# The low parts of the softmax maxima: from a round trip through DRAM to rows placed on chip

### What is the reference?

```python
x = x + attn_window(layernorm(x))     # each query sees 32 keys on either side
x = x + ((layernorm(x) @ CB.T) * (SCB / 127) + bias)
x = x + attn_causal(layernorm(x))     # q and k get a positional encoding
x = x + ((layernorm(x) @ CB.T) * (SCB / 127) + bias)
# attention: softmax(q k^T * scale) v, then a projection
```

### What was edited?

The three rows become twelve, one for each (part, head), and the low parts stay on chip. Row (part, head) of k holds ones in that head's block and zeros in the other three, from a constant that is loaded once for each of the three buffers, in place of memsets to one. TensorE turns the parts with four matmuls of 128 columns (one for each tile of 128 queries) in place of one, straight onto partitions 96 to 107; ScalarE copies 12 x 512 elements in place of 48 x 128; GpSimd then copies those twelve rows into q, the same for all four heads, in place of the store and the fetch. The score matmuls use 108 rows in place of 99.

```diff
+TOPS = 3 * HG
+TOP_ROWS = slice(6 * D, 6 * D + 3 * HG)
...
+    own_top = np.zeros((PARTS, HG, HG, S // 2), np.uint32)
+    for j in range(HG):
+        own_top[:, j, j] = 0x3F803F80
...
-        top_parts = m.sb("top_parts", [P, 2, PARTS, HG, TG], BF16)
-        low = m.sb("low", [PARTS * HG * TG, LOWS, P], BF16)
+        top_parts = m.sb("top_parts", [P, 2, TG, PARTS, HG], BF16)
+        low = m.sb("low", [P, LOWS, GW], BF16)
...
-                def fetch(n):
-
-                    k, g = n // QG, n % QG
-                    sp.wait_ge(low_kept[n % LOWS], 16 * (n // LOWS + 1))
-                    sp.dma_start(QA[ROWS:ROWS + PARTS, k % BUFS, :, PAD + g * GW:PAD + (g + 1) * GW],
-                                 scr["low"][n % (BUFS * QG)]).then_inc(low_in[k % BUFS][g], 16)
...
                 load(sp, 0, 0, qk_in[0])
+                for buf in range(BUFS):
+                    sp.dma_start(KA[TOP_ROWS, buf, :, PAD:PAD + S], con["own_top"].bitcast(BF16)).then_inc(own_in, 16)
...
-                    for _ in turned_in(n):
-
-                        sp.wait_ge(low_done, n_low + 1)
-                        sp.dma_start(scr["low"][n_low % (BUFS * QG)].rearrange("r j (t q) -> (r j t) q", t=TG),
-                                     low[:, n_low % LOWS, :]).then_inc(low_kept[n_low % LOWS], 16)
-                        n_low += 1
-                    for x, g in turned_in(n - 1):
-                        fetch(x * QG + g)
...
-                        pe.wait_ge(low_in[buf][g], 16 * arrivals(k))
-                    if half == 0 and u == 0 and k < BUFS:
+                        pe.wait_ge(low_in, k * QG + g + 1)
+                    if half == 0 and u == 0 and not k:
                         pe.wait_ge(mask_set, 1)
-                        pe.wait_ge(ones_set[k], 1)
+                        pe.wait_ge(own_in, 16 * BUFS)
...
-                        pe.matmul(bank_of(k, what, x)[0:PARTS * HG * TG, 0:P],
-                                  top_parts[:, n % 2].rearrange("p r j t -> p (r j t)"), w["ident_b"][:],
-                                  start=True, stop=True).then_inc(top_turned, 1)
+                        for t in range(TG):
+                            last = pe.matmul(bank_of(k, what, x)[TOP_ROWS, t * P:(t + 1) * P],
+                                             top_parts[:, n % 2, t].rearrange("p r j -> p (r j)"), w["ident_b"][:],
+                                             start=True, stop=True)
+                        last.then_inc(top_turned, 1)
...
-                            act.wait_ge(low_kept[n % LOWS], 16 * (n // LOWS))
-                        act.activation(low[:, n % LOWS, :], bank_of(k, "turn_top", g)[0:PARTS * HG * TG, 0:P],
+                            act.wait_ge(low_in, n - LOWS + 1)
+                        act.activation(low[TOP_ROWS, n % LOWS, :], bank_of(k, "turn_top", g)[TOP_ROWS, :],
                                        ACT.Copy).then_inc(low_done, 1)
...
+                def place(n):
+
+                    pool.wait_ge(low_done, n + 1)
+                    pool.tensor_copy(QA[TOP_ROWS, n // QG % BUFS, :, PAD + n % QG * GW:PAD + (n % QG + 1) * GW],
+                                     low[TOP_ROWS, n % LOWS, :].unsqueeze(1).broadcast_to([TOPS, HG, GW])
+                                     ).then_inc(low_in, 1)
...
-                    pool.tensor_tensor(half[:, 2], rest[:], half[:, 1], ALU.subtract).then_inc(split_4, 1)
+                    pool.tensor_tensor(half[:, :, 2], rest[:], half[:, :, 1], ALU.subtract).then_inc(split_4, 1)
+                    place(n)
```

More of the change, by code:

```diff
@@ L89, in constants @@
             "win_q": np.ascontiguousarray(win_q.reshape(P, -1)), "win_k": np.ascontiguousarray(win_k.reshape(P, -1)),
-            "pos_t": pos_t, "spread": np.ascontiguousarray(spread)}
+            "pos_t": pos_t, "own_top": own_top.reshape(TOPS, HG, -1).view(f), "spread": np.ascontiguousarray(spread)}
 class Memory:
@@ L676, in attention_phase @@
         top = m.sb("top", [P, 2, HG, TG])
-        neg = m.sb("neg", [P, HG, TG])
-        rest = m.sb("rest", [P, HG, TG])
-        top_parts = m.sb("top_parts", [P, 2, PARTS, HG, TG], BF16)
-        low = m.sb("low", [PARTS * HG * TG, LOWS, P], BF16)
+        neg = m.sb("neg", [P, TG, HG])
+        rest = m.sb("rest", [P, TG, HG])
+        top_parts = m.sb("top_parts", [P, 2, TG, PARTS, HG], BF16)
+        low = m.sb("low", [P, LOWS, GW], BF16)
         if windows:
@@ L696, in attention_phase @@
         part_set, o_set, mask_set, set_in, pads_set = (m.sem(n) for n in ("part_set", "o_set", "mask_set", "set_in", "pads_set"))
-        ones_set = [m.sem(f"ones_set{k}") for k in range(BUFS)]
+        own_in = m.sem("own_in")
         sums_in, inverted, inv_out = m.sem("sums_in"), m.sem("inverted"), m.sem("inv_out")
@@ L702, in attention_phase @@
         v_in = [m.sem(f"v_in{k}") for k in range(BUFS)]
-        low_kept = [m.sem(f"low_kept{i}") for i in range(LOWS)]
-        low_in = [[m.sem(f"low_in{k}_{g}") for g in range(QG)] for k in range(BUFS)]
+        low_in = m.sem("low_in")
         out_done = [m.sem(f"out_done{i}") for i in range(2)]
@@ L783, in _ @@
             def _(sp):
-                n_low = 0
-                def fetch(n):
-                    k, g = n // QG, n % QG
-                    sp.wait_ge(low_kept[n % LOWS], 16 * (n // LOWS + 1))
-                    sp.dma_start(QA[ROWS:ROWS + PARTS, k % BUFS, :, PAD + g * GW:PAD + (g + 1) * GW],
-                                 scr["low"][n % (BUFS * QG)]).then_inc(low_in[k % BUFS][g], 16)
                 def step_heads(x, k):
@@ L875, in scores @@
                                 q0 = g * GW + n * WQ
-                                last = pe.matmul(bank[:, n * WQ:(n + 1) * WQ], KA[0:ROWS + PARTS, buf, j, q0:q0 + P],
-                                                 QA[0:ROWS + PARTS, buf, j, PAD + q0:PAD + q0 + WQ],
+                                last = pe.matmul(bank[:, n * WQ:(n + 1) * WQ], KA[0:ROWS + TOPS, buf, j, q0:q0 + P],
+                                                 QA[0:ROWS + TOPS, buf, j, PAD + q0:PAD + q0 + WQ],
                                                  start=False, stop=(n == GW // WQ - 1))
@@ L880, in scores @@
                             diag = kb >= TG * g
-                            last = pe.matmul(bank[:, off:GW], KA[0:ROWS + PARTS, buf, j, PAD + kb * P:PAD + (kb + 1) * P],
-                                             QA[0:ROWS + PARTS, buf, j, PAD + g * GW + off:PAD + (g + 1) * GW],
+                            last = pe.matmul(bank[:, off:GW], KA[0:ROWS + TOPS, buf, j, PAD + kb * P:PAD + (kb + 1) * P],
+                                             QA[0:ROWS + TOPS, buf, j, PAD + g * GW + off:PAD + (g + 1) * GW],
                                              start=True, stop=not diag)
@@ L983, in _ @@
                 dve.memset(o_bank[:], 0.0).then_inc(o_set, 1)
-                dve.memset(KA[ROWS:ROWS + PARTS, 0, :, PAD:PAD + S], 1.0).then_inc(ones_set[0], 1)
-                dve.memset(KA[ROWS:ROWS + PARTS, 1, :, PAD:PAD + S], 1.0).then_inc(ones_set[1], 1)
                 dve.wait_ge(set_in, 32)
@@ L1040, in _ @@
                 pool.wait_ge(pads_set, 4)
-                pool.memset(KA[ROWS:ROWS + PARTS, 2, :, PAD:PAD + S], 1.0).then_inc(ones_set[2], 1)
-                pool.wait_ge(ones_set[2], 1)
+                def place(n):
[3 more added lines that the diff above has]
+                                     ).then_inc(low_in, 1)
                 for n in range(QG * STEPS):
@@ L1051, in _ @@
                         pool.wait_ge(split_4, n)
-                    pool.tensor_scalar(neg[:], top[:, n % 2], -1.0, None, ALU.mult).then_inc(neg_done, 1)
+                        pool.wait_ge(low_in, n)
+                    pool.tensor_scalar(neg[:], top[:, n % 2].rearrange("p j t -> p t j"), -1.0, None, ALU.mult).then_inc(neg_done, 1)
                     pool.wait_ge(neg_done, n + 1)
-                    pool.tensor_copy(half[:, 0], neg[:]).then_inc(split_1, 1)
+                    pool.tensor_copy(half[:, :, 0], neg[:]).then_inc(split_1, 1)
                     pool.wait_ge(split_1, n + 1)
-                    pool.tensor_tensor(rest[:], neg[:], half[:, 0], ALU.subtract).then_inc(split_2, 1)
+                    pool.tensor_tensor(rest[:], neg[:], half[:, :, 0], ALU.subtract).then_inc(split_2, 1)
                     pool.wait_ge(split_2, n + 1)
-                    pool.tensor_copy(half[:, 1], rest[:]).then_inc(split_3, 1)
+                    pool.tensor_copy(half[:, :, 1], rest[:]).then_inc(split_3, 1)
                     pool.wait_ge(split_3, n + 1)
-                    pool.tensor_tensor(half[:, 2], rest[:], half[:, 1], ALU.subtract).then_inc(split_4, 1)
+                    pool.tensor_tensor(half[:, :, 2], rest[:], half[:, :, 1], ALU.subtract).then_inc(split_4, 1)
+                    place(n)
         m.barrier_and_clear()
@@ L1082, in program @@
         v = nc.dram_tensor("values", (SP_, B * H * VW), F32, kind="Internal").ap()
```

(5 more changed lines are left out.)

### What did one profiled run look like?

The page is one execution under the profiler, slowest core; times in us unless marked ns, Lnnn a source line. Parts: engine busy times, 40 slices in busy tenths (PEclk is TensorE's granted clock), DMA queues, the critical chain, the costliest instruction groups (busy, mean ns, idle before and its releaser), DMA issues. The chain is left out here.

```text
span 2910.8 us, 61149 instructions
## 1 busy us (share of the span) xinstructions
PE 2624.4 (90%) x22340; PEld 1358.2 (47%) x22404; DVE 2140.2 (74%) x6715; ACT 1712.7 (59%) x2375; POOL 488.4 (17%) x1075
## 2 busy tenths in 40 slices
PE   6957777767999599999999999999999999999788
PEld 5845555556998433333333333333333333333278
DVE  5657677655665598888887888888888888888156
ACT  6943444443666336666666666666666666666533
POOL 4641111114554300000000000000000000000043
PEclk9978898888999779999999999999999999999899
DMA  7778888857764731122022022022022022000284
GB/s 237 255 228 179 188 190 184 182 122 225 233 198 152 202 73 38 25 61 56 8 61 57 7 61 58 6 61 58 6 61 62 15 48 61 14 7 10 67 255 147
DMA packets 289476, 302.81 MB, mean 104 GB/s; under 512 B 133268, under 2 KB 243128, under 8 KB 289144
## 3 DMA queue, kind: packets, MB, share of 16 engines
q1 hardware_dynamic: 289176, 298.90, 40.1%
HBM read 193.16 MB, written 105.66 MB: 103 GB/s over the span
## 5 line engine op out<-in xcount | busy, mean ns | idle before, releaser
L959 ACT ACTIVATE causal_probs<-causal_s_bank 128x1024 f32<-128x1024 f32 (+3 forms) x1280 | 1095.8, 894 | 499.2 <-PE causal_s_bank L881 345.2
L1022 DVE TENSOR_REDUCE causal_part<-causal_m_bank 128x1 f32<-128x512 f32 x1536 | 1010.1, 685 | 187.6 <-PE causal_m_bank L930 178.8
L930 PE MATMUL causal_m_bank<-causal_KA,causal_QA 96*128 96x512 bf16 (+3 forms) x2560 | 802.8, 357 | 49.3 <-DMA causal_KA<-k_parts 24.8
L881 PE MATMUL causal_s_bank<-causal_QA,causal_KA 99*128 99x512 bf16 (+3 forms) x2560 | 707.2, 348 | 3.6 <-DMA causal_QA<-low_maxima 1.5
L910 PE MATMUL causal_o_bank<-causal_probs,causal_V 128*17 128x512 f32 (+3 forms) x5120 | 591.9, 534 | 0.4 <-ACT causal_probs L959 0.4
L930 PEld LDWEIGHTS causal_m_bank<-causal_KA,causal_QA 96*128 96x128 bf16 x2560 | 211.9, 97 | 724.2 <-DVE causal_part L1022 338.8
L1019 DVE CUSTOM_DVE_ANT_0 causal_junk<-causal_m_bank,causal_mask_q 128x128 bf16<-128x128 f32 (+3 forms) x1024 | 484.2, 483 | 81.9 <-PE causal_m_bank L930 81.8
L1011 DVE CUSTOM_DVE_ANT_0 window_junk<-window_m_bank,window_mask_q 128x192 bf16<-128x192 f32 x1024 | 294.3, 353 | 107.9 <-PE window_m_bank L927 104.3
L881 PEld LDWEIGHTS causal_s_bank<-causal_QA,causal_KA 99*128 99x128 bf16 x2560 | 240.7, 98 | 187.3 <-ACT causal_probs L959 20.9
L1052 POOL TENSOR_SCALAR causal_neg<-causal_top 128x16 f32<-128x16 f32 x64 | 16.2, 253 | 1613.1 <-DVE causal_top L1029 1613.1
L959 ACT ACTIVATE window_probs<-window_s_bank 128x1024 f32<-128x1024 f32 x128 | 130.6, 1023 | 172.8 <-PE window_s_bank L876 172.8
(11 more groups left out here) (159 smaller groups left out, 2847.1 us busy)
## 6 DMA issues: line engine op xcount, KB each, us to landing
window_QA<-q_parts SPq DMA_DIRECT2D x96, 256.0 KB, 5.4
window_KA<-k_parts SPq DMA_DIRECT2D x96, 256.0 KB, 5.3
causal_QA<-q_parts SPq DMA_DIRECT2D x96, 256.0 KB, 5.2
causal_KA<-k_parts SPq DMA_DIRECT2D x96, 256.0 KB, 5.7
window_V<-values SPq DMA_DIRECT2D x32, 544.0 KB, 7.5
q_parts<-first_parts SPq DMA_DIRECT2D x32, 384.0 KB, 2.9
k_parts<-first_parts SPq DMA_DIRECT2D x32, 384.0 KB, 2.9
q_parts<-middle_parts SPq DMA_DIRECT2D x32, 384.0 KB, 2.8
```

Source lines behind the costliest of these rows:

```text
L881: last = pe.matmul(bank[:, off:GW], KA[0:ROWS + PARTS, buf, j, PAD + kb * P:PAD + (kb + 1) * P], QA[0:ROWS + PARTS, buf, j, PAD + g * GW + ...
L930: last = pe.matmul(bank[:, 0:n], q_tile(t), KA[0:ROWS, buf, j, PAD + c * GW:PAD + c * GW + n], start=True, stop=True)
L959: act.activation(probs[:, n_pv % 2, 2 * half:2 * half + 2, off:GW], s_bank[:, n_half % 2, :, off:GW], ACT.Exp, scale=score_scale).then_inc ...
L1022: ins = dve.tensor_reduce(part[:, j, t, c:c + 1], bank[:, 0:n], AX, ALU.max)
```

### What were the times without the change?

| what | value |
|---|---|
| median of three runs | 2919.23 us (2914.11 to 2920.7) |
| profiled execution | 2912.53 us, span 2910.8 us |
| TensorE matmul (PE) busy | 2624.4 us, 90% |
| VectorE (DVE) busy | 2140.2 us, 74% |
| ScalarE (ACT) busy | 1712.7 us, 59% |
| GpSimd (POOL) busy | 488.4 us, 17% |
| mean granted TensorE clock | 0.954 |

### What did the forecast say?

Window stage taken as bound by TensorE's wait for low parts, then the load queue; causal stage by TensorE. 2919 - 40 + 15 = 2894 us; predicted 2892 us, range 2850 to 2922.

### Faster or slower?

Run time went down by 1.1%.

The kernel after takes 2885.68 us (median of four runs, 2878.61 to 2893.71) against 2918.4 us of four runs of the kernel before beside them: the ratio is 0.989, 95% interval 0.9859 to 0.9922. The predicted time was 2892 us.

The account below looks back on a forecast made before the run.

Parts of the forecast that it names:

- The window stage, -40 us predicted: Window attention stage: TensorE's 80.2 us wait for low parts goes, but only part returns; some 420 us become about 380.
- the cap: Window stage: not all 80 us come back, because the queue of loads is the next limit; gain 40 us.
- the 0.94: Window stage: the share of time the DMA engines are busy could rise from 0.86 to about 0.94.
- the 420 us: Length of window stage the prediction started from, expected to become about 380 us.
- the step from the wait to the gain: Window stage: low parts return late behind V's loads in one in-order queue; removing TensorE's 80.2 us wait gives about 40 us.
- next limit: Window stage: once the wait goes, the queue of loads bounds it, with DMA engines already busy 0.86.
- The causal stage, +15 us predicted: Causal attention stage: extra matmuls cost 13 us and ScalarE's longer copy a few us, +15 us in all.
- The extra matmuls: Causal stage turns: one matmul becomes four, 0.07 us for each extra one, 64 x 3 x 0.07 = 13 us.
- the premise that what is added counts in full: Causal stage: TensorE is busy 1507 of 1529 us with hardly any wait, so what is added counts.
- The longer copy by ScalarE: Causal stage: copy goes from 0.27 to 0.60 us, holding a bank of three longer; mostly hidden, a few us.
- The strongest way to a slower time: Window stage returns only 10 us, 64 causal turns each stall 0.4 us; about 2948 us; chance of slower 0.14.
- The constant rows: Load of about 0.6 MB of constant rows replaces three memsets; cost near zero.

### Why was the prediction right, and where its reasons were not?

**The main cause.** The kernel is faster because the one in-order queue that issues every transfer has less to issue in the window-attention stage. Before, it was issuing for 367.7 of the 396 us between 232 and 628 us, 105.4 of them for the small stores and fetches of the low parts of the maxima. Without those the stage fell from 460.3 to 416.6 us. With the stores and fetches put back beside the new on-chip path, so that nothing used what they fetched, the stage took 460.2 us again; with them left in the kernel before but issued from ScalarE's queue, it took 420.9 us, and the whole kernel gained as much (ratio 0.9893, against 0.989 for the change).

**The window stage, -40 us predicted, -43.7 us measured: right in size.** What held was the cap: 80.2 us of TensorE's waiting would not all come back, because transfers were the next limit, and the DMA share would rise from 0.86 to about 0.94. It went from 0.84 to 0.93 in the steady part, for the same 333 us of DMA work, and when 13 of the 16 loads of V were left out the stage fell by another 33.8 us, so transfers still set its length. In part the closeness is luck: no row gave the 0.94, it was a guess, and the 420 us that it was applied to are 40 us short of the stage as measured between its matmuls (460.3 us).

**What failed is the step from the wait to the gain.** The prediction took TensorE's wait for the rows, which came back from DRAM late behind the loads in the one queue, as the loss, and the queue of loads as the "next limit". That the queue's order made the rows late was right; but the queue's time was the limit already. With the trips (the stores and fetches of the low parts) kept but unused, TensorE did not wait for rows and the stage was not shorter: VectorE then waited 56.4 us for the softmax sums, the next small transfer in the queue, and TensorE for VectorE. With the sums moved to another queue, VectorE waited 52.5 us for the store of the inverses, and the stage took 457.5 us. With the trips of the kernel before moved to ScalarE's queue instead, 31.5 us of waiting for the rows stayed and the stage was short (420.9 us). Taking out the queue's own waits ahead of the stores changed nothing either (459.9 us). Of the 105.4 us of issuing that the change removed, 60.6 us came back as longer holding of V's loads (+28.1) and of the outputs, sums and inverses (+32.5, of which some 30 are the 13 stores of the inverses, now the first small transfers behind V). So the gain was not the issuing removed but the idle time of the DMA engines that went with it: from 63 us of the steady part to 25, which is why a cap taken from that idle time came out right.

The Trainium skill's page "DMA: Bandwidth & Descriptors", section "Issuing engines are not separate DMA queues", says that starting transfers from several engines saves only the sequencer's time to start them, which it calls "usually small relative to the DMA itself". The run with the trips moved to ScalarE's queue is in keeping with that: the DMA engines' busy time stayed about the same (0.93 of 356 us, 331 us, against 333), and one 12 KB store took 0.34 us to issue and about 5.3 us to land. No run shows that a second queue saves nothing else. Summed over 64 trips in a queue that issues nearly all the time, the saving was not small: 39.4 us of a 460.3 us stage.

**The causal stage, +15 us predicted, +2.9 us measured: mis-sized.** The extra matmuls were sized well: a turn takes 0.32 us to the next matmul's start in place of 0.17 us, 9.6 us for 64 turns, where 13 us were estimated. But from the first turn to the last the stage grew by only 2.1 us (1682.2 to 1684.3), so most was absorbed; TensorE's idle time there fell from 24.7 to 22.0 us, and where the rest went was not tried. The other runs bear this out: 1682.5 us in the one that keeps the single matmul, 1683.4 to 1684.4 us in the five with four. The step that failed here is the premise that what is added counts in full because TensorE is busy 1507 of 1529 us. The longer copy by ScalarE (0.59 us in place of 0.27 us), for which "a few us" were added, shows no cost: TensorE waits 20.1 us for the banks of the maxima in this stage, before 20.5. The strongest way to a slower time, a stall of 0.4 us at every causal turn beside a window stage that gives back only 10 us, did not happen.

**The constant rows, "near zero" predicted.** Their load makes the window stage's first maxima matmul start 6.2 us later. Spread on chip from a small load, it starts 4.9 us earlier than with the load, but the stage's end moves by only 1.7 us, and the time can't be told from the change's (ratio 0.9882, 0.9863 to 0.9901). In the end near zero was about right, though not at the start.

**The sum.** The 3.0 us in the last stage (153.2 to 156.2 us) are near the size by which it varies between kernels whose last stage is the same: in the six others it took 152.8 to 155.2 us. The causal term, too large by some 12 us, and the window stage's 3.7 us more than paid for the late start and for this, so the total landed within 7 us of the 2892 us. That errors of opposite sign nearly cancel is luck.

### What carries over to other kernels?

Where one queue issues all transfers, add up its own issuing time over a stage before believing any wait behind it: where it issues nearly all the time (93% here) while the DMA engines still idle (share 0.84), the wait that the profile shows may be merely its first urgent item. A high issuing share alone proves nothing: after the change it is still 91%, now because the loads hold the queue, with the DMA engines at 0.93. Small transfers can cost such a queue as much as large ones (0.71 us for a 12 KB fetch, 0.63 us for a 256 KB load), so take them out of it, either on chip or by issuing them from another engine; the second took some ten lines here and gained the same. Test a suspected wait by keeping the work and dropping the dependence: if the time stays, the wait was a symptom.

### What did the runs show of the hardware that was not expected?

Issuing from a queue that was not full took 0.34 us for the 12 KB store and 0.71 us for the 12 KB fetch, while the other queue was busy with loads. In the busy queue six loads of 256 KB took 3.8 us to issue, 0.63 us each: bytes hardly show in these issuing times. What stands ahead shows: the 32 KB store of the inverses took 0.4 us on average behind the small trips, and 2.7 us once it stood right behind the loads of V.

In the window stage TensorE sometimes stops inside a group of matmuls with nothing that the profile names; from the timeline of the kernel after, the last five of six matmuls of a maxima group, which started 3.21 us late:

```profile
352.05 0.57 PE L916 MATMUL window_m_bank<-window_KA,window_QA 96*128 96x192 bf16 x5 [3.21 <-issue]
```

Eleven such stops of over 0.8 us, 18.8 us together, stand in the stage; before, there is none. A full DMA share does not explain them: with the old trips kept (share 0.85) there are six (7.5 us), with 13 loads of V left out (0.79) four (7.2 us), with the trips on ScalarE's queue (0.93) four (5.2 us). The trace's record of transfers gives a lead: on the queue that the profile's page calls "q8 instruction" 61 transfers of 16 KB run in this stage, one in about 7 us, and ten of the eleven stops end 1.3 to 1.6 us after one of them ended. That points to TensorE waiting for its own instructions to be fetched; it is likely and not shown, as no run isolated it, and why the kernel before has no such stop stays open.
